# Cross-attention block on one core: score products issued three times, half-size side jobs, and weight rounding begun in the projections

## The edit

A common helper `weight_rounder` rounds the weights in 48 pieces of 512 columns with double-buffered loads. The first 22 pieces are done by GpSimd in `projections`, ahead of its first copy of q for the attention; the other 26 are done in `attention`, at most two per block of rows. In `attention` the score products of banks 0 and 2 of each tile are issued three times in a row with the same operands into the same bank; the semaphore is incremented by the last. Each side job of TensorE is cut in half: one half follows bank 0 of the next tile, the other follows banks 1 and 2. The padding of `qint` and the small block that cleared it go, and `vdiag` uses part of `ctxT`.

```diff
+REPEATS = 3
+PIECE = 512
+EARLY = 22
+def weight_rounder(nc, pool, buffers, sems, views, first, last):
+    def load(n):
+        wait(pool, s_wr, n - first - 1)
+        src = wg_flat[n, :, :] if n < WG_PIECES else wl_flat[n - WG_PIECES, :, :]
+        pool.dma_start(w_in[:, n % 2, :], src).then_inc(s_win[n % 2], 16)
+    def piece(n):
+        k = n - first
+        if k == 0:
+            load(n)
+        if n + 1 < last:
+            load(n + 1)
...
+        nc.gpsimd.tensor_scalar(w_sig[:, :], w_in[:, n % 2, :], E4M3_SHIFT, 0.0, ALU.mult, ALU.max).then_inc(s_wabs, 1)
...
+        wait(pool, s_wout, k * 16)
+        nc.gpsimd.tensor_tensor(w_out[:, :], w_neg[:, :], w_sig[:, :], ALU.subtract).then_inc(s_wr, 1)
+        pool.wait_ge(s_wr, k + 1)
...
+        pool.dma_start(dst, w_out[:, :]).then_inc(s_wout, 16)
 # projections, GpSimd
+                for n in range(EARLY):
+                    round_piece(n)
                 pool.wait_ge(s_qint, 1)
                 nc.gpsimd.tensor_copy(qrep[:, :, :, :], ...)
                 pool.wait_ge(s_qrep0, 1)
+                pool.wait_ge(s_wout, 16 * EARLY)
 # attention, GpSimd, for each block t of rows
-                    round_weights(2 * t)
-                    load_weights(2 * t + 1)
+                    for n in late[2 * t:2 * t + 1]:
+                        round_piece(n)
                     if t > 0:
                         store(t - 1)
-                    round_weights(2 * t + 1)
+                    for n in late[2 * t + 1:2 * t + 2]:
+                        round_piece(n)
 # attention, TensorE
-                    nc.tensor.matmul(banks(T, u, 1), q3T[0:PARTS * HD, h, :],
-                                     k3T[0:PARTS * HD, h, u * BANK:(u + 1) * BANK],
-                                     start=True, stop=True).then_inc(s_scores, 1)
+                    for again in range(REPEATS if u in (0, 2) else 1):
+                        last = nc.tensor.matmul(banks(T, u, 1), q3T[0:PARTS * HD, h, :],
+                                                k3T[0:PARTS * HD, h, u * BANK:(u + 1) * BANK],
+                                                start=True, stop=True)
+                    last.then_inc(s_scores, 1)
...
                     scores(T, 3)
                     if T + 1 < TILES:
-                        for u in range(3):
-                            scores(T + 1, u)
-                    jobs(T // H, T % H)
+                        scores(T + 1, 0)
+                    jobs(T // H, T % H, 0)
+                    if T + 1 < TILES:
+                        scores(T + 1, 1)
+                        scores(T + 1, 2)
+                    jobs(T // H, T % H, 1)
```

More of the change, by code:

```diff
@@ L48 @@
 RING = 7
+REPEATS = 3
+PIECE = 512
+WG_PIECES = 2 * D * F // P // PIECE
+WL_PIECES = F * D // P // PIECE
+EARLY = 22
 GROUPS_KEPT = 3
@@ L71, in carry, with projections @@
     eng.sem_inc(passed, 1)
-def projections(nc, x2, c2, A_Wq, A_bq, A_Wkv, A_bkv, keep):
+def weight_rounder(nc, pool, buffers, sems, views, first, last):
+    w_in, w_sig, w_neg, w_out = buffers
+    s_win, s_wabs, s_wsig, s_wsum, s_wr, s_wout = sems
+    wg_flat, wgd_flat, wl_flat, wld_flat = views
+    def load(n):
[8 more added lines that the diff above has]
+            load(n + 1)
+        pool.wait_ge(s_win[n % 2], 16 * ((n // 2) - (first + (n - first) % 2) // 2 + 1))
+        nc.gpsimd.tensor_scalar(w_sig[:, :], w_in[:, n % 2, :], E4M3_SHIFT, 0.0, ALU.mult, ALU.max).then_inc(s_wabs, 1)
+        nc.gpsimd.tensor_scalar(w_neg[:, :], w_in[:, n % 2, :], -E4M3_SHIFT, 0.0, ALU.mult, ALU.max).then_inc(s_wabs, 1)
+        pool.wait_ge(s_wabs, k * 3 + 2)
+        nc.gpsimd.tensor_tensor(w_sig[:, :], w_sig[:, :], w_neg[:, :], ALU.add).then_inc(s_wabs, 1)
+        pool.wait_ge(s_wabs, k * 3 + 3)
+        nc.gpsimd.tensor_scalar(w_sig[:, :], w_sig[:, :], E4M3_LEAST, None, ALU.max).then_inc(s_wsig, 1)
+        pool.wait_ge(s_wsig, k + 1)
+        nc.gpsimd.tensor_tensor(w_neg[:, :], w_in[:, n % 2, :], w_sig[:, :], ALU.add).then_inc(s_wsum, 1)
+        pool.wait_ge(s_wsum, k + 1)
+        wait(pool, s_wout, k * 16)
+        nc.gpsimd.tensor_tensor(w_out[:, :], w_neg[:, :], w_sig[:, :], ALU.subtract).then_inc(s_wr, 1)
+        pool.wait_ge(s_wr, k + 1)
+        dst = wgd_flat[n, :, :] if n < WG_PIECES else wld_flat[n - WG_PIECES, :, :]
+        pool.dma_start(dst, w_out[:, :]).then_inc(s_wout, 16)
+    return piece
+def projections(nc, x2, c2, A_Wq, A_bq, A_Wkv, A_bkv, weights, keep):
     k3T, vint, vscale, vout, qint, stats, ident, identb, qrep = keep
@@ L108, in projections @@
         vr4 = sb("vr4", [P, DC], FP32)
-        vdiag = sb("vdiag", [P, DC, P], FP32)
+        vdiag = ctxT[:, 0, :, :]
         ones = sb("ones", [P, P], FP32)
+        w_in = sb("w_in", [P, 2, PIECE], FP32)
+        w_sig = sb("w_sig", [P, PIECE], FP32)
+        w_neg = sb("w_neg", [P, PIECE], FP32)
+        w_out = sb("w_out", [P, PIECE], BF16)
         ps_ctxT = pb("ps_ctxT")
@@ L137, in projections @@
         s_qrep0 = sem("first_q_repeated")
+        s_win = [sem(f"w_loaded{i}") for i in range(2)]
+        s_wabs, s_wsig, s_wsum, s_wr, s_wout = (sem("w_abs"), sem("w_sigma"), sem("w_summed"), sem("w_rounded"),
+                                                sem("w_stored"))
         with nc.Block() as block:
@@ L181, in _ @@
                 nc.gpsimd.memset(ones[:, :], 1.0).then_inc(s_ones, 1)
+                round_piece = weight_rounder(nc, pool, (w_in, w_sig, w_neg, w_out),
+                                             (s_win, s_wabs, s_wsig, s_wsum, s_wr, s_wout), weights, 0, EARLY)
+                for n in range(EARLY):
+                    round_piece(n)
                 pool.wait_ge(s_qint, 1)
@@ L410, in _, with attention @@
                 dve.wait_ge(s_vsum, 1)
-def attention(nc, x2, A_Wp, A_bp, A_wg, A_wl, x1_d, wg_d, wl_d, keep, x1_mv):
+def attention(nc, x2, A_Wp, A_bp, x1_d, weights, keep, x1_mv):
     k3T, vint, vscale, vout, qint, stats, ident, identb, qrep = keep
[L416 to L423, removed]
     TILES = NT * H
@@ L446, in attention @@
         mv = sb("mv2", [P, 2], FP32)
[L447 to L450, removed]
+        w_in = sb("w_in_b", [P, 2, PIECE], FP32)
+        w_sig = sb("w_sig_b", [P, PIECE], FP32)
+        w_neg = sb("w_neg_b", [P, PIECE], FP32)
+        w_out = sb("w_out_b", [P, PIECE], BF16)
         ps = ctx.enter_context(nc.psum_tensor("scores", [P, RING, BANK], FP32))
@@ L466, in attention @@
         s_bn, s_mv, s_kept = sem("bn2_done"), sem("mean_var2"), sem("moments_kept")
-        s_wabs = sem("w_abs")
-        s_win, s_wsig, s_wsum, s_wr, s_wout = (sem("w_loaded"), sem("w_sigma"), sem("w_summed"),
-                                               sem("w_rounded"), sem("w_stored"))
+        s_win = [sem(f"w_loaded_b{i}") for i in range(2)]
+        s_wabs, s_wsig, s_wsum, s_wr, s_wout = (sem("w_abs_b"), sem("w_sigma_b"), sem("w_summed_b"), sem("w_rounded_b"),
+                                                sem("w_stored_b"))
         s_Wp, s_bp = sem("Wp_in"), sem("bp_in")
@@ L528, in store @@
                     pool.wait_ge(s_x1out, (t + 1) * 16)
[L530 to L552, removed]
+                round_piece = weight_rounder(nc, pool, (w_in, w_sig, w_neg, w_out),
+                                             (s_win, s_wabs, s_wsig, s_wsum, s_wr, s_wout), weights, EARLY, WG_PIECES + WL_PIECES)
                 pool.wait_ge(s_bp, 16)
+                late = list(range(EARLY, WG_PIECES + WL_PIECES))
                 for t in range(NT):
-                    load_weights(2 * t)
                     if t + 1 < NT:
@@ L569, in _ @@
                 pool.wait_ge(s_x1out, 16 * NT)
-                pool.wait_ge(s_wout, 32 * WN)
+                pool.wait_ge(s_wout, 16 * len(late))
             @block.tensor
@@ L587, in pv_part, with recip_rows @@
                         last.then_inc(s_pv, 1)
-                def recip_rows(t):
-                    pe.wait_ge(s_rsum, t + 1)
-                    for g in range(NG):
+                def recip_rows(t, gs):
+                    if 0 in gs:
+                        pe.wait_ge(s_rsum, t + 1)
+                    for g in gs:
                         last = nc.tensor.matmul(pm[:, g * P:(g + 1) * P],
@@ L595, in recip_rows @@
                                                 ident[:, :], start=True, stop=True)
-                    last.then_inc(s_R, 1)
+                    if NG - 1 in gs:
+                        last.then_inc(s_R, 1)
                 def project(t, c):
@@ L605, in project, with q_transposes @@
                         last.then_inc(s_proj, 1)
-                def q_transposes(t, b):
-                    wait(pe, s_qrep, t)
-                    for h in range(HB):
+                def q_transposes(t, b, hs):
+                    if 0 in hs:
+                        wait(pe, s_qrep, t)
+                    for h in hs:
                         last = nc.tensor.transpose(pq[0:PARTS * HD, h, :],
```

(92 more changed lines are left out.)

## The program it belongs to

```python
x = x + xattn(_layernorm(x), ctx, Wq, bq, Wkv, bkv, Wp, bp)
#   q, k, v quantised to 255 levels (q, k per row and head, v per channel)
#   attn = softmax(q k^T); attn quantised to 255 levels; out = (attn v) Wp + bp
x = x + ffn(_layernorm(x), w_gating, w_linear)
#   gelu(x8 @ w_gating8[0]) * (x8 @ w_gating8[1]) -> 8 bit -> @ w_linear8
```

## Baseline

| what | value |
|---|---|
| median of 3 runs | 1358.84 us (1356.31 to 1360.31) |
| the profiled execution's own time | 1363.51 us |
| its span in the trace | 1361.7 us |
| busy share over the span | PE 79%, DVE 81%, ACT 64%, POOL 41% |
| 60 to 180 us (projections) | PE busy 117.6 of 120 us, granted clock 1.00 |
| 980 to 1120 us (attention) | PE busy 110.5 of 140 us, granted clock 0.60, DMA share 1.04 |
| 1190 to 1300 us (feed-forward) | PE busy 109.2 of 110 us, granted clock 0.98 to 1.00 |

### Profiler output for the unedited kernel

One profiled execution on the slowest core, in us unless ns is written; L12 is line 12 of the kernel. 1 busy time (PEld: TensorE's weight loads), 2 busy tenths in 40 slices (PEclk: granted clock), 3 DMA queues, 4 the chain that ended last, 5 costly groups with the idle time before them and its releaser, 6 DMA issues. The chain is left out here.

```text
span 1361.7 us, 20359 instructions
## 1 busy us (share of the span) xinstructions
PE 1076.6 (79%) x6971; PEld 442.3 (32%) x6988; DVE 1100.4 (81%) x2017; ACT 877.1 (64%) x1493; POOL 552.6 (41%) x393
## 2 busy tenths in 40 slices
PE   4999992777787778877877768788777875499997
PEld 2444441123332233332322323233233332244443
DVE  2888887888988988889898898888988883567766
ACT  0222220787777777777777767677777773588886
POOL 0000000554845649456484582746558455000000
PEclk9999996557566565655656656565675655699999
DMA  4433321899998999999999999999999995800001
GB/s 162 93 93 91 87 54 36 183 186 191 181 190 166 181 174 184 188 180 181 178 174 187 185 173 169 166 183 187 172 193 178 176 194 101 315 1 32 32 1 62
DMA packets 593423, 199.43 MB, mean 146 GB/s; under 512 B 569264, under 2 KB 575408, under 8 KB 593328
## 3 DMA queue, kind: packets, MB, share of 16 engines
q1 hardware_dynamic: 584432, 172.27, 68.2%
q0 software_dynamic: 7936, 23.08, 6.1%
q10 hardware_dynamic: 960, 2.88, 0.6%
HBM read 40.89 MB, written 14.68 MB: 41 GB/s over the span
## 5 line engine op out<-in xcount | busy, mean ns | idle before, releaser
L785 ACT ACTIVATE prob<-scores,bias,stats 128x1024 uint16<-128x1024 f32 (+2 forms) x512 | 611.8, 1199 | 221.7 <-DVE bias L735 219.7
L622 PE MATMUL scores<-k3T,q3T 96*128 96x512 bf16 x1024 | 469.0, 570 | 197.6 <-ACT prob L785 191.7
L724 DVE TENSOR_REDUCE least<-scores 128x1 f32<-128x1024 f32 (+1 forms) x256 | 291.4, 1138 | 6.8 <-PE scores L622 3.9
L731 DVE TENSOR_REDUCE least<-scores 128x1 f32<-128x512 f32 x256 | 176.4, 689 | 91.6 <-PE scores L622 89.4
L622 PEld LDWEIGHTS scores<-k3T,q3T 96*128 96x128 bf16 x1024 | 83.1, 113 | 478.9 <-ACT prob L785 433.1
L721 DVE TENSOR_REDUCE least<-scores 128x1 f32<-128x512 f32 (+1 forms) x256 | 193.9, 757 | 9.6 <-PE scores L622 8.4
L582 PE MATMUL misc<-probT,vint 128*32 128x128 f16 x4096 | 131.9, 309 | 7.0 <-DMA probT<-prob 6.2
L582 PEld LDWEIGHTS misc<-probT,vint 128*32 128x32 f16 x4096 | 98.4, 138 | 108.1 <-issue 97.6
L539 POOL TENSOR_SCALAR w_sig<-w_in 128x768 f32<-128x768 f32 x32 | 88.9, 2778 | 106.1 <-DMA x_scratch<-x 60.8
L735 DVE CUSTOM_DVE_ANT_0 moved<-least,stats 128x3 f32<-128x3 f32 x256 | 114.5, 447 | 9.0
L785 ACT ACTIVATION_READ_ACCUMULATOR prob<-scores,bias,stats 128x1 f32 x512 | 99.5, 194 | 0.0
(11 more groups left out here) (110 smaller groups left out, 1335.2 us busy)
## 6 DMA issues: line engine op xcount, KB each, us to landing
w_in<-in_L_ffn_w_gating_dram POOLq DMA_DIRECT2D x32, 256.0 KB, 5.7
ctx_in<-in_ctx_dram SPq DMA_DIRECT2D x16, 256.0 KB, 2.7
x_in<-in_x_dram SPq DMA_DIRECT2D x16, 256.0 KB, 2.9
xres<-in_x_dram SPq DMA_DIRECT2D x16, 256.0 KB, 3.6
w_in<-in_L_ffn_w_linear_dram POOLq DMA_DIRECT2D x32, 128.0 KB, 5.8
probT<-prob SPq DMA_TRANSPOSE x256, 4.6
wg_scratch<-w_out POOLq DMA_DIRECT2D x32, 128.0 KB, 2.3
x_scratch<-x POOLq DMA_DIRECT2D x16, 256.0 KB, 4.4
```

The lines of the kernel that those rows point to most:

```text
L622: nc.tensor.matmul(banks(T, u, 1), q3T[0:PARTS * HD, h, :], k3T[0:PARTS * HD, h, u * BANK:(u + 1) * BANK], start=True, stop=True).then_inc ...
L724: nc.vector.tensor_reduce(least[:, T % 2, 1:2], banks(T, n, 3 - n), axis=AX_X, op=ALU.max, negate=True).then_inc(s_least, 1)
L731: nc.vector.tensor_reduce(least[:, T % 2, 2:3], banks(T, 3, 1), axis=AX_X, op=ALU.max, negate=True).then_inc(s_least, 1)
L785: nc.scalar.activation(prob[:, T % PBUF, u * BANK:(u + n) * BANK], banks(T, u, n), ACT.Exp, bias=bias[:, T % PBUF:T % PBUF + 1], scale=sta ...
```

## Measured

Run time went up by 7.1%.

The changed kernel takes 1458.06 us (median of 4 runs, 1451.71 to 1462.27) against 1357.78 us for the kernel before in the same comparison: a ratio of 1.0713, 95% interval 1.0678 to 1.0749. It is 100 us slower. The profiled execution took 1455.01 us, its span is 1453.2 us, 91.5 us longer than before.

What follows compares the result with a forecast made beforehand. Attention was taken as the bound where the change acts, with VectorE's busy time, about 3.05 us a tile, as floor. Sum: 1359 - 75 (attention) + 10 (projections), feed-forward unchanged, = 1294 us, range 1250 to 1350.

Steps and rivals of the forecast that it cites:

- Halved side jobs stand less in its way: Attention: shorter side jobs delay the fourth score bank less; with the higher clock, 0.3 of 0.45 us back per tile.
- 75 us less: Attention: 256 tiles at 0.3 us gained each.
- Then the fourth bank arrives about 0.2 us sooner.: Attention, each tile: with TensorE's clock lifted, the fourth bank's scores reach VectorE about 0.2 us sooner.
- A tile stream that saturates it should lift the clock, to 0.9 or so: Attention: repeated products keep TensorE busy, raising its granted clock from near 0.6 to 0.9 or so.
- over 4 us: Attention: TensorE's need per tile with eight score products and side jobs if the clock is 1.2 GHz.
- strongest way to the other side: Attention: clock swings at 75% busy, half the tiles take over 4 us; mean 3.7 us, ending near 1420 us.
- Projections, 10 us more: Projections: 22 early weight pieces on GpSimd, then the copy of q, end later than 235 us; 10 us added.
- GpSimd and VectorE slowing each other: Projections: named as a possible further cost beyond the added 10 us, without a size.
- 10.6 us each and 243 us: Projections: about 10.6 us per 512-column weight piece on GpSimd; 22 pieces begun near 10 us end at 243 us.
- The transposing DMAs as a hidden limit: Attention: these DMAs fill the DMA engines to a share of 1.0; if they limit, most of the gain is lost.

## Looking back

### Why the prediction was wrong

The main cause of the measured 100 us is an order that the prediction did not check. The change does not only halve TensorE's side jobs (the parts of a product with v, transposes and projections that it does between the scores), with one place behind bank 0 of the next tile's scores and one behind its bank 2. It starts each where it started before, so that it ends half a tile later. The last part of each product with v so moved to the next tile, behind the bank 3 product and three bank 0 products of the next scores, while ScalarE's copy of the result kept its place in ScalarE's instruction order. ScalarE does nothing until the part comes, and its exponentials, which free the score banks, wait behind the copy. With every side job moved one of these places earlier, and nothing else changed, the kernel took 1398.2 us instead of 1458.1, and ScalarE's wait ahead of these copies fell from 106.9 to 14.6 us (7.1 in the kernel before). The attention, from its first to its last reduction of bank 3, fell from 946.2 to 890.9 us, against 893.1 in the kernel before, which had more of GpSimd's rounding beside it. The rest, some 40 us, is in the main the longer projections: in that run the first of these reductions still starts 36.9 us later than before. Two copies in the changed kernel's trace show the size:

```profile
665.75 0.37 ACT L811 ACTIVATE attn<-misc,vout 128x128 f32<-128x128 f32 x1 [0.29 <-PE misc L609]
...
681.02 0.37 ACT L811 ACTIVATE attn<-misc,vout 128x128 f32<-128x128 f32 x1 [2.93 <-PE misc L609]
```

The first fell in a stretch at 2.4 GHz and cost 0.29 us; for the second TensorE was at 1.2 GHz until shortly before, and it cost 2.93 us.

Point by point:

- **"Halved side jobs stand less in its way", 0.3 us back on each tile.** This step failed, in sign. The wait for the fourth bank did fall (89.4 to 22.2 us over the whole trace), but ScalarE's 106.9 us and VectorE's 118.0 us for banks 1 and 2 came in its place, and a tile went from 3.50 to 3.71 us. In place of 75 us less the attention took 54 us more. The wait for banks 1 and 2 is not ScalarE's order alone: with the jobs moved earlier it was still 106.3 us. Halved jobs without repeats and without early rounding took 1367.2 us, 10 us more than before; ScalarE had 56.5 us of these waits there, so most of them can have cost nothing. With the repeats on TensorE added they were 95.6 us and the kernel took 1431.8 us; that the repeats used up ScalarE's slack is the likely reading, not one that a run shows by itself.
- **"Then the fourth bank arrives about 0.2 us sooner."** The sum had the repeats bring the banks sooner and put their own length in front of the banks at nothing. With the repeats alone in the kernel before, the clock was at 2.4 GHz for 81% of the attention and VectorE's wait for the fourth bank fell from 89.4 to 41.8 us, but that for banks 1 and 2 rose from 3.9 to 38.7 and that for bank 0 from 8.4 to 22.8 us: 103.3 us in all against 101.7. So the clock could not give back what the sum expected, even without the halves.
- **"A tile stream that saturates it should lift the clock, to 0.9 or so".** The direction was right, the size not: the mean granted clock from 300 to 1100 us was 0.83, against 0.60 before. With the repeats alone it was 0.91 there. In the changed kernel the clock was at 2.4 GHz for 67% of the attention's time against 19%. But TensorE was 98% busy from 805.8 to 843.4 us (36.83 of 37.60 us) at a granted clock of 0.50 throughout: being busy did not bring the full clock back, as it had in the projections. The Trainium skill, page "TensorE: Matmul & The Clock Gate", Part 1, says that "the default state is throttled, and activity releases the throttle"; the projections agree (98% busy at 1.00), this stretch does not, if activity is what the profile shows as busy. Its pattern was four score products and half a product with v, over and over, 2.37 us each.
- **What the clock is worth.** In the kernel before a tile took 3.24 us at 2.4 GHz (24 tiles) and 3.47 us at 1.2 GHz, a small difference on few tiles. The repeats made the lower level dear, 4.70 us a tile, since eight products of 0.43 us and a side job fill TensorE. The prediction had "over 4 us" for that, and its strongest way to the other side, a swinging clock with a mean tile of 3.7 us, met the mean of 3.71 us. That agreement is largely luck: repeats alone, in the old order, had slow tiles too (11 of 4.61 us), and took 1352.2 us (ratio 0.9951, 0.9920 to 0.9983).
- **Projections, 10 us more.** This term was mis-sized: 38.5 us. The prediction named the reason, GpSimd and VectorE slowing each other, and gave it no price. VectorE's last instruction ended 31.2 us later (266.53 against 235.34 us), because GpSimd's arithmetic stretched it: a copy of 16 columns from 109 to 590 ns, a scalar operation from 427 to 853 ns. With the loads and stores kept and the arithmetic left out the stage ended as before, and single products with halved jobs took 1349.3 us instead of 1386.8. The other 7.3 us are GpSimd's own tail behind VectorE's end, its last piece and the copy of q. GpSimd was late by itself as well: the first piece took 11.2 us to the start of the next, and the 22 took 11.7 us each on average and ended at 267.8 us, where the prediction had 10.6 us each and 243 us. The Trainium skill, page "GPSIMD Engine Reference", section "Specifications", names SBUF interfaces shared with VectorE, with contention for its two-port modes and for two inputs in SBUF; the trace agrees in part, as one operation with two SBUF inputs went from 684 to 1078 ns while one that reads PSUM stayed at 692, but two others with two SBUF inputs did not grow (683 and 681 ns, 692 and 686). Part of the 38.5 us comes back: with single products the attention was 12.8 us shorter with fewer pieces left, so that the early pieces cost 19.6 us net there; in the full change it was 26.3 us.
- **The transposing DMAs as a hidden limit.** No trace shows one: the median time to landing was 4.4 us after and 4.6 before, the DMA share between 560 and 700 us fell from 1.00 to 0.86, and ScalarE did not wait for them.

What stays open: with the jobs moved earlier and no early rounding, halves and repeats together took 1388.1 us (1368.4 to 1402.6), repeats with whole jobs 1352.2. In the traces the attention's longest stretch at 1.2 GHz is 20.5 us in the first and 13.7 us in the second, 37.6 us in the changed kernel. VectorE's wait for banks 1 and 2 was 117.7 us in the first and 38.7 in the second, so part of this loss shows at the banks that a half now parts from bank 0. Whether the short pattern holds the clock down, or the place between banks 0 and 1 costs by itself, was not told apart.

### What to carry to other kernels

When a job is split and spread over an engine's order, write down for each last part which instruction of which other engine waits for it, and whether that one moved too: here half a tile of shift was worth 60 us of 100. Work added to an engine to raise its clock also stands in front of what others wait for: count it. Slack hides such an error until something else uses it up, so measure the parts of a change alone and together. Idle time on GpSimd next to a busy VectorE isn't free, here above all for VectorE's copies and scalar operations.

### What the runs showed of the hardware

- TensorE can stay at 1.2 GHz for 37.6 us while its records show it 98% busy (805.8 to 843.4 us in the changed kernel).
- In the projections a GpSimd operation beside a long VectorE one was stretched too: an addition of 512 columns that usually took 1.26 us took 5.31 us while VectorE ran a scalar operation of 4.69 us on 8192 columns.
- Some kernels with repeated products scatter more from run to run: 1343.9 to 1368.5 us for repeats alone, 1368.4 to 1402.6 us for repeats and halves with the jobs moved earlier and no early rounding, against 1351.2 to 1365.6 us in 15 runs of the kernel before. The changed kernel itself did not (1451.7 to 1462.3 us in 4 runs).
